# x read back on GpSimd's queue behind the output weights, ternary steps kept out of a block's last three steps, first norm released by the last attention matmul

## What was changed

Three things are edited. (a) The 32 reads of x (256 KB each) leave SyncE's queue, where they stood between the denominators' transfers of blocks 24 to 31; the first 24 now stand on GpSimd's queue behind the output weights `WO0`, whose one load is split in eight, and ahead of the loads `WQ1` and `WK1`; the last 8 stand behind these and wait for the last block's copy. (b) The ternary steps of a block are issued from its steps 0 to 12, a quarter of them at step 0, none at steps 13 to 15, where they were spread over all 16. (c) ScalarE's first quarter of the normalization waits for the last attention matmul (`s_pv`) where it waited for the normalization of block 30 by its denominators (`s_nrm`).

```diff
--- before.py
+++ after.py
@@ -714,7 +714,7 @@
                                 lambda c, r: WV[1][r, c * 512:(c + 1) * 512])
                     else:
                         if j == 0:
-                            e.wait_ge(d_wo0, 16)
+                            e.wait_ge(d_wo0, 128)
                             e.wait_ge(s_nrm, 26 + 2 * a)
                         g = duo(lambda c, r: WO0[r, c * 1024 + j * 256: c * 1024 + j * 256 + 128],
                                 lambda c, r: Y0[r, c * 2048 + a * 512: c * 2048 + a * 512 + 512],
@@ -1197,7 +1197,7 @@
     def act_wo0(e):
         for q in range(4):
             if q == 0:
-                e.wait_ge(s_nrm, NB - 1)
+                e.wait_ge(s_pv, 15 * NB)
                 e.wait_ge(f_ev, NFILL)
             ln_quarter_act(e, 0, q)
         for q in range(2):
@@ -1514,7 +1514,11 @@
                 normalize(b - 3)
             if i in ends:
                 take_fill(ends[i])
-            want = TPB[b] * (kt + 1) // 16 - TPB[b] * kt // 16
+            want = TPB[b] * (kt + 4) // 16 - TPB[b] * (kt + 3) // 16
+            if kt == 0:
+                want = TPB[b] * 4 // 16
+            elif kt > 12:
+                want = 0
             for _ in range(want):
                 next(tern)
                 nt += 1
@@ -1844,12 +1848,26 @@
         assert len(at_n) == 5
         for i in range(4):
             e.wait_ge(d_st[i], 16 * 16)
-        e.dma_start(WO0[:, :], dram["wo0"]).then_inc(d_wo0, 16)
-
-    def pool_ffn0(e):
+
+        def load_x(tc):
+            for q in range(8):
+                o = q * 512
+                e.dma_start(X[:, tc * 4096 + o:tc * 4096 + o + 512],
+                            dram["x"][tc, :, o:o + 512]).then_inc(d_xr[tc], 16)
+
+        for q in range(8):
+            e.dma_start(WO0[:, q * 1024:(q + 1) * 1024],
+                        dram["wo0"][:, q * 1024:(q + 1) * 1024]).then_inc(d_wo0, 16)
         e.wait_ge(af_mm, fill_at["KQ", 7, 3] + 1)
+        load_x(0)
+        load_x(1)
+        load_x(2)
         e.dma_start(WQ1[:, :], dram["wq1"]).then_inc(d_qk1, 16)
         e.dma_start(WK1[:, :], dram["wk1"]).then_inc(d_qk1, 16)
+        e.wait_ge(po_ev, NB)
+        load_x(3)
+
+    def pool_ffn0(e):
         for vh, n in ((0, 29), (1, 30)):
             e.wait_ge(f_dmm, 2 * (n - 16) - 16 + 18)
             e.dma_start(SLOT[1 + vh][:, :], dram["wv1"][vh]).then_inc(d_wv1, 16)
@@ -1949,12 +1967,6 @@
         e.wait_ge(d_xh[2], 16)
         e.dma_start(BVB[:, :], dram["bv0"].partition_broadcast(128)).then_inc(d_bv, 16)
 
-        def load_x(n, k):
-            for q in range(n, n + k):
-                tc, o = q // 8, (q % 8) * 512
-                e.dma_start(X[:, tc * 4096 + o:tc * 4096 + o + 512],
-                            dram["x"][tc, :, o:o + 512]).then_inc(d_xr[tc], 16)
-
         def load_w(n):
             k = n % 16
             src = dram["w1b"][k] if k < 8 else dram["w2b"][k - 8]
@@ -1965,8 +1977,6 @@
             dt = DT[:, (b % 2) * 8:(b % 2) * 8 + 8]
             e.wait_ge(po_ev, b + 1)
             e.dma_start(dram["den"][b:b + 1, :], TU0[b % 3][64:65, :]).then_inc(d_dn, 16)
-            if b == NB - 1:
-                load_x(24, 8)
             e.wait_ge(d_dn, 16 * (b + 1))
             e.dma_start(dt, dram["den"][b].rearrange("(p f) -> p f", f=8)).then_inc(d_dt, 16)
             e.wait_ge(s_rc, b + 1)
@@ -1975,10 +1985,6 @@
             if b >= 2:
                 e.wait_ge(s_nrm, b - 1)
             e.dma_start(RB0[b % 2][0:64, :], dram["rden"][b].partition_broadcast(64)).then_inc(d_rb, 16)
-            if b == 24:
-                e.wait_ge(af_mm, fill_at["KQ", 7, 3] + 1)
-            if 24 <= b < 30:
-                load_x(4 * (b - 24), 4)
             if b == 30:
                 for i in range(4):
                     e.wait_ge(d_st[i], 16 * 16)
```

## The computation

```python
def attn(x, Wqkv, bqkv, Wo, bo):                  # 16 heads of 64, 2048 tokens
    q, k, v = split((x @ Wqkv.T + bqkv), 3)
    attn = softmax(einsum('bhqd,bhkd->bhqk', q, k) / 8)
    return einsum('bhqk,bhkd->bhqd', attn, v) @ Wo.T + bo

def ternary(w):
    scale = max(mean(abs(w)), 1e-8)
    return clip(round(w / scale), -1, 1)          # W1, W2: 4096 x 1024 each

x = x + attn(layernorm(x), Wqkv, bqkv, Wo, bo)
h = gelu(layernorm(x) @ ternary(W1).T + b1)
x = x + h @ ternary(W2).T + b2
# layer 1: linear attention and a gated feed-forward part, not touched
```

## Where the time went without the edit

| | |
|---|---|
| time, median of 3 runs (lowest to highest) | 2037.67 us (2033.89 to 2039.65) |
| profiled execution, its time | 2038.67 us |
| profiled execution, span of the slowest core (core 6) | 2037.1 us |
| spans of the 8 cores | 2022.4 to 2037.1 us |
| TensorE matmuls busy | 1882.6 us (92%) |
| ScalarE busy | 980.6 us (48%) |
| VectorE busy | 892.2 us (44%) |
| GpSimd busy | 216.4 us (11%) |
| chain that ended last, by engine | TensorE 73%, DMA 9%, ScalarE 5%, VectorE 5%, issue 4% |

### Profiler output for the unedited kernel

How to read it: one execution, slowest core, us unless ns; L and a number is a source line. 1 busy time by engine, 2 the same in 40 slices (tenths; PEclk the granted TensorE clock), 3 DMA queues, 4 the chain that set the end, 5 groups by cost and what they waited for, 6 DMA issues and landing times.

```text
span 2037.1 us, 34092 instructions; the slowest of 8 cores (2022.4 to 2037.1 us)
## 1 busy us (share of the span) xinstructions
PE 1882.6 (92%) x12069; PEld 891.1 (44%) x12176; DVE 892.2 (44%) x1357; ACT 980.6 (48%) x1090; POOL 216.4 (11%) x353
## 2 busy tenths in 40 slices
PE   5999999899879899999999997877889999999999
PEld 2454444444324344444444444444434444444444
DVE  3556788767712441011301138765645442133321
ACT  3499999899989544200540045665635210011100
POOL 2211232212200000000000022221100000000000
PEclk9999999999999999999999998988999999999999
DMA  8566677857662322221222220123263436534234
GB/s 124 119 175 160 167 219 227 237 159 212 201 136 68 99 83 63 82 83 63 76 70 83 67 99 23 40 54 75 68 142 57 76 66 123 129 63 83 42 64 112
DMA packets 86177, 218.53 MB, mean 107 GB/s; under 512 B 26176, under 2 KB 26176, under 8 KB 81920
## 3 DMA queue, kind: packets, MB, share of 16 engines
q0 software_dynamic: 34352, 139.48, 29.4%
q1 hardware_dynamic: 51664, 76.86, 12.4%
HBM read 241.99 MB, written 29.88 MB: 133 GB/s over the span
## 4 chain that ended last, share of the span: by engine, by line
PE 73%; DMA 9%; ACT 5%; DVE 5%; issue 4%; DVEq 2%; SPq 0%; ACTq 0%; POOL 0%; POOLq 0%
PE PS L1108 16%; PE PS L831 11%; PE PS L817 11%; PE PS L1122 8%; PE PS L673 6%; ACT P L1192 4%; PE PS L650 3%; PE PS L685 2%; DMA DT<-den 2%; PE PS L692 2%; PE PS L933 2%; DMA den<-TU 2%; DMA WSL<-w 1%; PE PS L785 1%; DMA rden<-DT 1%
## 5 line engine op out<-in xcount | busy, mean ns | idle before, releaser
L1192 ACT ACTIVATE P<-PS,NEGC 128x1024 bf16<-128x1024 f32 x512 | 541.4, 1120 | 45.2 <-PE PS L650 44.4
L673 PE MATMUL PS<-P,V 64*65 64x512 bf16 x2048 | 314.8, 382 | 15.3 <-DVE TU L1453 10.7
L817 PE MATMUL PS<-XL,SLOT 128*128 128x512 bf16 x1004 | 222.9, 379 | 1.1
L831 PE MATMUL PS<-H,SLOT 128*128 128x512 bf16 x1003 | 220.2, 379 | 3.0 <-ACT H L1224 1.9
L650 PE MATMUL PS<-QP,KP 64*128 64x512 bf16 x1024 | 205.1, 379 | 18.7 <-ACT P L1192 14.6
L1304 ACT ACTIVATE SGT<-PS 128x512 bf16<-128x512 f32 x96 | 57.2, 597 | 333.8 <-PE PS L1108 330.9
L1224 ACT ACTIVATE H<-PS,B 128x512 bf16<-128x512 f32 x128 | 87.0, 687 | 236.7 <-PE PS L817 236.4
L1108 PE MATMUL PS<-XL,SLOT 128*128 128x512 bf16 x752 | 180.1, 379 | 0.8
L1108 PE MATMUL PS<-XL,WU 128*128 128x512 bf16 x753 | 180.0, 379 | 0.8
L1564 DVE SCALAR_TENSOR_TENSOR X<-PS,B,X 128x512 f32<-128x512 f32 x32 | 24.0, 751 | 333.9 <-PE PS L831 333.9
L673 PEld LDWEIGHTS PS<-P,V 64*65 64x65 bf16 x2048 | 116.2, 107 | 120.6 <-issue 64.6
(11 more groups left out here) (260 smaller groups left out, 2609.2 us busy)
## 6 DMA issues: line engine op xcount, KB each, us to landing
WSL<-w POOLq DMA_DIRECT2D x128, 512.0 KB, 5.8
RB<-rden SPq DMA_DIRECT2D x64, 256.0 KB, 3.6
SLOT<-w1b SPq DMA_DIRECT2D x16, 1024.0 KB, 5.5
SLOT<-w2b SPq DMA_DIRECT2D x16, 1024.0 KB, 5.5
SLOT<-wg POOLq DMA_DIRECT2D x12, 1024.0 KB, 9.9
WU<-wu POOLq DMA_DIRECT2D x12, 1024.0 KB, 14.4
SLOT<-wd POOLq DMA_DIRECT2D x16, 768.0 KB, 7.8
w1b<-WTB POOLq DMA_DIRECT2D x32, 256.0 KB, 4.2
```

Source lines behind the costliest of these rows:

```text
L673: m = e.matmul(bank(4 + a)[0:65, :], V0[rows, v + 65 * a: v + 65 * a + 65], P0[(NKT * b + t) % 6][rows, a * 512:(a + 1) * 512], **fl)
L817: m = e.matmul(bank(r % 6), W[:, c * 512 + fi * 128: c * 512 + fi * 128 + 128], xlp(tc, c), start=(c == 0), stop=(c == 7))
L831: m = e.matmul(bank(r % 6), W[:, k * 128:(k + 1) * 128], H0[:, k * 1024 + col * 512: k * 1024 + col * 512 + 512], start=(k == 0), stop=(k ...
L1192: e.activation(P0[i % 6][:, :], bank(2 * (i % 2), 2), AF.Exp, bias=NEGC[:, pr % 2:pr % 2 + 1]).then_inc(s_exp, 1)
```

## Expected

ScalarE was taken to set attention's pace and TensorE to run almost gapless from the first feed-forward matmul. Gains of 8 (norm), 5 (reads) and 4 us (ternary), 17 in all, took 2037.7 to 2021 us, between 2011 and 2033.

## Measured

The kernel now needs 1.7% more time.

The change makes the kernel slower: 1.0167 times the time of the kernel before, with a 95% interval of 1.0148 to 1.0186, so some 34 us on 2036.6 us, the median of four executions of the kernel before. Executions in which a whole die ran slower are left out of all ratios and times here.

What follows compares the result with a forecast made beforehand.

Steps and rivals of the forecast that it cites:

- its count for this part: Ternary steps in attention: kept from a block's end they let the result's copy start on time; 4 us gain counted.
- The danger: At a block's start in attention: a quarter of the ternary steps at step 0 can hold up fills; no separate size.
- The gain that was counted: Attention blocks: TensorE's wait for the copy of a block's result, 10.7 us in 6 cases; 4 us counted.
- The reads of x were to gain 5 of 8 us: Denominator stores, last blocks: with x on the other queue the 21.25 us store overtakes; 5 of 8 us counted.
- the way that the prediction named for the other side: 12 MB on GpSimd's queue slow denominator transfers; first output piece waits some 20 us longer, about 2046 us; slower: chance 0.07.
- The earlier norm was to gain 8 us: First norm quarter after attention: ready before TensorE finishes three pieces it runs first; 8 us, wait plus slow matmuls.
- The 6.3 us wait: First norm: TensorE's 6.30 us wait for ScalarE's first quarter, counted as saved in full.
- the 2 us of slow matmuls: 16 matmuls behind the first norm's wait: 270 ns each against about 216, with gaps between weight loads; some 2 us.

## Review

### Why the prediction was wrong

2021 us were forecast, a gain of 17 us from three parts; the measured ratio is 1.0167 [1.0148, 1.0186], a loss of some 34 us.

**The main cause is the ternary schedule, and in it the steps put at a block's step 0.** With the schedule alone the kernel took 1.0147 times the time of before, about 30 us more; with only its front part, a block's earliest ternary steps moved to step 0 and the block's end left as it was, 1.0130 times, about 26.5 us more; with only its end part, the last steps drawn in to step 12, two executions gave 2037 us, no slower than before. In these traces VectorE runs its instructions in the order of its queue. At a block's start it comes to the copy of the last block's result only when TensorE has finished that block, and the first fill of the new block (a piece of other matmul work woven into attention) already waits to be evicted. A ternary step put between the two held that eviction up by 2.26 us at the start of block 13, TensorE stood idle 2.27 us longer before its next fill, and ScalarE, which sets the pace of attention, 2.28 us longer before its next exponential. Over all blocks TensorE's waits for evictions rose from 6.7 us to 36.2 us with the schedule alone, and ScalarE's idle time behind the scores from 44.4 to 73.5 us (73.2 in the whole change).

**The step of the prediction that failed** is its count for this part: "a quarter of them at step 0 can hold up fills; I count 4 us" of gain, where the schedule alone measured a loss of 30 us. The danger was named and not priced. Its price stood in the trace of before: the eviction of the keys begins 1.14 us after the copy's start, TensorE already stood idle 0.38 us for it, and a comparing ternary step takes some 2.3 us (0.75 and 1.28 us for its two instructions, and the gaps between). So there was no slack for the 2.3 us, and 24 of the 32 blocks have at least one ternary step at step 0 after the change, where none had one before. The gain that was counted did come, and is small beside it: the waits for the copy fell from 10.7 us to 0.3 us with the schedule alone.

**The clock added to it.** Behind the longer wait at the start of block 13 TensorE's granted clock was 0.50, the lower of its two levels, from 334 to 337 us, and a fill's matmul took 0.63 us instead of 0.37; in the kernel before it stayed at 1.00 there. The windows below run from the copy of the first block's result to the last values matmul and give busy us (instructions) of PE, PEld, DVE, ACT and POOL, the granted clock, the DMA share and GB/s; first the kernel before, then the one with the schedule alone.

```profile
104.32:673.72 569.40, 519.75 (x4738) 256.01 (x4734) 362.48 (x486) 524.94 (x515) 104.40 (x195) 0.99 0.62 177
```

```profile
102.53:703.74 601.21, 534.91 (x4736) 258.87 (x4733) 362.36 (x486) 526.41 (x515) 105.05 (x195) 0.95 0.59 166
```

The same work takes 31.8 us longer. Some 15 us of that is longer busy time of TensorE's matmuls at the lower mean clock, the other 17 us its idle time. Added up from the granted clock of each half microsecond, this stretch holds (an estimate) some 17 us at the lower level before, 55 with the schedule alone, 41 with its front part only and 17 with its end part only. So about half of the loss shows as slower matmuls; how much of the idle time hangs on these in turn was not separated.

**The reads of x were to gain 5 of 8 us, since a 4 KB denominator store would no longer stand behind them.** The store did get past them: it took 8.64 us in place of 21.25. But the reads alone had not made it slow. In the kernel before, the next store stood directly behind four reads too and took 3.54 us; the slow one had 3 MB of weights moving on the other queue beside it. After the change the weights and 24 reads were issued in one go on that queue, and while they moved, five transfers of the denominators in a row took 7.7 to 9.3 us each. In the whole change block 28, where the first output piece waits for them, got 5.7 us longer (26.2 to 31.9 us); with the reads and the earlier norm but the old schedule it was 1.5 us longer (27.8 us). This is the way that the prediction named for the other side, at about a quarter of the size given there, and it is not the main cause: without the ternary schedule the rest of the change measures 1.0001 [0.9987, 1.0015]. The moved reads were not run alone; set against 0.9981 [0.9966, 0.9995] for the earlier norm alone, they show no gain, and a loss of some 4 us that is not clear of the noise. The Trainium skill says (DMA: Bandwidth & Descriptors, section "Queues, rings and completion order") that each DMA engine takes turns between the queues that have work for it, a packet at a time. The trace agrees in that the store overtook the reads on the other queue, 8.64 us against 21.25; it shows as well that taking turns does not keep a small transfer quick, since the four transfers that follow the store took 2.32 to 3.54 us before and 7.70 to 9.29 us after.

**The earlier norm was to gain 8 us: 6.3 us of wait and 2 us of slow matmuls.** Alone it gave 0.9981 [0.9966, 0.9995], some 4 us, and the stretch from the last values matmul to the first feed-forward matmul was 1.8 us shorter in the trace (49.75 to 47.94 us). The 6.3 us wait did vanish. What was overlooked first is the next waiter: the second norm starts once VectorE has read the first norm's sums out of PSUM, which in its queue stands behind the last block's denominators, and TensorE, there earlier now, waited 3.17 us for that. The reads of x do not explain this: the second wait comes with them unmoved. Nor were the 2 us of slow matmuls gained. The prediction spoke of gaps between weight loads; in the trace the slow matmuls stand where TensorE was on its lower clock level, granted 0.50 from 682 to 688 us, within and behind the wait of the kernel before, and with the earlier norm alone the clock was at 0.50 again from 698 to 703 us, behind the new wait.

**What stays open.** With the ternary steps spread over steps 2 to 12, nothing at step 0 and nothing at the end, the kernel still took 1.0060 [1.0044, 1.0076], 12 us more than before. Other evictions than the first are held up as well: TensorE's waits for keys and queries were 13.0 us there (3.1 before), and the longest, 4.43 us, stands behind two ternary steps of which the second had to wait for its weights to be loaded. Which of the moved steps make up the 12 us was not tried. That the block's end costs nothing rests on two executions. The parts' traces come from different cores, whose spans differ by 13 to 30 us within one execution, so single blocks should not be read to the microsecond.

### What to carry to other kernels

Before work is moved to an earlier place in an in-order queue, look at what now comes right behind it, and read from the trace how long the engine waiting for that can do without: here 2.3 us of work was put ahead of an eviction for which TensorE was already waiting, and the like in 24 of 32 blocks, to save 10.7 us in all. A wait that is taken away was worth only the distance to the next one in line: here 6.3 us at the first norm became 3.17 us at the second. Follow the chain on to the next waiter before counting a wait in full. Transfers moved to another queue no longer stood in front of the small ones, but issued all at once they slowed five small transfers in a row to 7.7 us and more. And before a slow transfer is put down to what stands ahead of it on its queue, look for another one that stands the same way: here it took 3.54 us.

### What was not expected of the hardware

While the output weights and 24 reads of x moved together, at 296 GB/s in the mean of 600 to 620 us of the kernel after, the 4 KB stores of the denominators on the other queue took 8.64 and 9.00 us; in the kernel before, once the weights had landed, the second of these stores took 3.54 us, although four reads of x (1 MB) stood directly ahead of it on its own queue. It took both, reads ahead and weights beside, to make a store of 21.25 us.

A single wait that grew from 0.38 to 2.65 us at the start of a block went with a fall of TensorE's granted clock from 1.00 to 0.50 right behind it, for some 3 us of matmuls at that lower level. With the ternary schedule alone, the mean granted clock over the attention blocks was 0.95 where it had been 0.99.
